# Reordering the projections of a fused attention and gated-expert kernel, with two transposes moved from TensorE to DMA

## The edit

Per tile, the units now run as KV, A, Q0, W0, W1, B, Q1, and the PSUM banks are dealt out anew. Stage d's normalisation moves into stage c, right behind W1: it is split into f16 halves in its own layout and both halves are transposed by DMA into the layout that A and the router read; the gated products likewise, ahead of B. The twelve f32 TensorE transposes of a tile are gone. The residual x1 is copied by DMA within SBUF to a buffer of its own, in which the second residual is added and from which the result is stored. A half tile's queries go to DRAM in one DMA and come back stacked in three, instead of twelve DMAs between SBUF buffers. The list of its own for the last three iterations is dropped. The key and value weights are loaded and prepared ahead of the query weights.

```diff
-LINEAR = ((("Q0", "a"), ("KV", "a"), ("W0", "c")),
-          (("Q1", "a"), ("B0", "d"), ("W1", "c")),
-          (("A", "d"), ("B1", "d")))
+LINEAR = ((("KV", "a"), ("W0", "c"), ("B1", "d")),
+          (("A", "d"), ("W1", "c"), ("Q1", "a")),
+          (("Q0", "a"), ("B0", "d")))
+UNITS = ("KV", "A", "Q0", "W0", "W1", "B", "Q1")
-TURN_AT = {8: "X0", 9: "X1", 14: "S", 27: "z", 37: "m", 50: "k"}
+TURN_AT = {9: "S", 23: "m", 50: "k"}
...
-            def turn_blocks(i, name, src, first):
-                b, use = turn_at(i, name)
-                pe.wait_ge(turn_free[b], use)
-                for j in range(4):
-                    t = pe.transpose(turn[b][:, j * P:(j + 1) * P], src[:, (first + j) * P:(first + j + 1) * P], ident[:, :])
-                t.then_inc(turn_ready[b], 1)
...
+            def turn_parts(hi, lo, count, parts, dst, turned_sem):
+                sp.wait_ge(hi, count)
+                sp.sem_inc(sync_at, 1)
+                sp.wait_ge(lo, count)
+                sp.sem_inc(sync_at, 1)
+                for src, to in zip(parts, dst):
+                    sp.dma_start_transpose(to[:, :, :], src).then_inc(turned_sem, 16)
...
+            def copy_x1(i, tile):
+                sp.wait_ge(*emptied(i - 1, "W1"))
+                sp.sem_inc(sync_at, 1)
+                if not isinstance(tile, int) or tile > 0:
+                    sp.wait_ge(out_stored, 16 * tile)
+                sp.sem_inc(sync_at, 1)
+                sp.dma_start(x1_kept[:, :], x1[:, :]).then_inc(x1_copied, 16)
...
+            def write_queries(i, tile, h):
...
+                sp.dma_start(q_kept[h].rearrange("s j d g t -> (j d) s (g t)"),
+                             qf[:, :, 4 * h:4 * h + 4, :].rearrange("p s g t -> p s (g t)")).then_inc(q_written[h], 16)
+            def stack_queries(tile, h):
...
+                for slot, part in enumerate((0, 1, 0)):
+                    sp.dma_start(qt[DH * slot:DH * (slot + 1), :, 4 * h:4 * h + 4, :],
+                                 q_kept[h, part].rearrange("j d g t -> d j g t")).then_inc(q_stacked[h], 16)
...
+            def x1_high(i, on):
+                act.wait_ge(ln_done[1], on["c"] + 1)
...
+                act.activation(x1_parts[0], x1_norm[:, :], ACT.Copy).then_inc(x1_hi, 1)
+            def x1_low(on):
+                dve.wait_ge(x1_hi, on["c"] + 1)
+                dve.tensor_tensor(x1_parts[1], x1_norm[:, :], x1_parts[0], ALU.subtract).then_inc(x1_lo, 1)
+            def gated_low(on):
+                dve.wait_ge(z_hi, on["d"] + 1)
+                dve.tensor_tensor(z_parts[1], z_gated[:, :, :].rearrange("p e r -> p (e r)"), z_parts[0], ALU.subtract).then_inc(z_lo, 1)
...
-            def tail_iteration(i):
...
```

More of the change, by code:

```diff
@@ L165, in xattn_ffn_kernel @@
         xn_h, xn_l = (xn[:, n, :].bitcast(F16) for n in range(2))
-        qf_h, qf_l = (sb(f"qf_{p}", [P, KV_HEADS, P], F16) for p in "hl")
+        qf = sb("qf", [P, 2, KV_HEADS, P], F16)
+        qf_h, qf_l = (qf[:, n, :, :] for n in range(2))
+        q_kept = nc.dram_tensor("q_kept", [2, 2, GROUP, DH, GROUP, P], F16, kind="Internal").ap()
         qt = sb("qt", [STACK, GROUP, KV_HEADS, P], F16)
@@ L195, in xattn_ffn_kernel @@
         x1 = spare[WO].rearrange("p b n -> p (b n)")
-        x1_norm = xn[:, :, :].rearrange("p s n -> p (s n)")
+        x1_kept, x1_norm = sb("x1_kept", [P, D]), sb("x1_norm", [P, D])
+        x1_parts = [sb(f"x1_{p}", [P, D], F16)[:, :] for p in "hl"]
+        z_parts = [sb(f"z_{p}", [P, Z], F16)[:, :] for p in "hl"]
         x1t_h, x1t_l = (spare[WA][:, n, :].bitcast(F16).rearrange("p (k t) -> p k t", k=KT) for n in range(2))
@@ L245, in xattn_ffn_kernel @@
         ctx_hi, ctx_scaled, ctx_split = sem("ctx_hi"), sem("ctx_scaled"), sem("ctx_split")
-        q_hi = sem("q_hi")
+        q_hi = [sem(f"q_hi{n}") for n in range(2)]
         ctx_maxed, kv_maxed, kv_spreaded = sem("ctx_maxed"), sem("kv_maxed"), sem("kv_spreaded")
@@ L320, in turn_at @@
             return b, uses(TURNS[b], i, name)
-        def high_at(i, name):
-            b = bank_of(TURNS, name)
-            return b, uses(tuple(u for u in TURNS[b] if u[0] in HIGH_FIRST), i, name)
         def lin_at(i, name):
             b = bank_of(LINEAR, name)
[L329 to L332, removed]
+            return b, uses(LINEAR[b], i, name)
         def emptied(i, name):
@@ L346, in peaks @@
             return PEAKS.index(n) + 1
[L348 to L353, removed]
         def engine_loop(eng, iteration):
@@ L396, in store @@
                 sp.sem_inc(sync_at, 1)
-                sp.dma_start(out[on["d"]], residual(on["d"])[:, :]).then_inc(out_stored, 16)
+                sp.dma_start(out[on["d"]], x1_kept[:, :]).then_inc(out_stored, 16)
             def turn_probs(on, g):
@@ L410, in turn_probs @@
                 sp.dma_start_transpose(pt[:, par, :, :], p_split[par]).then_inc(pt_turned[par], 16)
[L412 to L427, removed]
+            def write_queries(i, tile, h):
+                if not isinstance(i, int) or i > 0:
+                    sp.wait_ge(q_stacked[h], 48 * tile)
+                sp.sem_inc(sync_at, 1)
+                sp.wait_ge(*emptied(i, f"Q{h}"))
+                sp.sem_inc(sync_at, 1)
+                sp.dma_start(q_kept[h].rearrange("s j d g t -> (j d) s (g t)"),
+                             qf[:, :, 4 * h:4 * h + 4, :].rearrange("p s g t -> p s (g t)")).then_inc(q_written[h], 16)
@@ new lines, in turn_parts, with turn_x @@
+            def turn_parts(hi, lo, count, parts, dst, turned_sem):
+                sp.wait_ge(hi, count)
+                sp.sem_inc(sync_at, 1)
+                sp.wait_ge(lo, count)
+                sp.sem_inc(sync_at, 1)
+                for src, to in zip(parts, dst):
+                    sp.dma_start_transpose(to[:, :, :], src).then_inc(turned_sem, 16)
+            def turn_x(i, tile):
+                if not at(tile, 0):
+                    b, use = lin_at(i - 1, "Q1")
+                    sp.wait_ge(lin_ready[b], use + 1)
+                sp.sem_inc(sync_at, 1)
+                turn_parts(xn_hi, xn_lo, tile + 1, (xn_h, xn_l), (xt_h, xt_l), xt_turned)
@@ L429, in iteration @@
+            def copy_x1(i, tile):
+                sp.wait_ge(*emptied(i - 1, "W1"))
+                sp.sem_inc(sync_at, 1)
+                if not isinstance(tile, int) or tile > 0:
+                    sp.wait_ge(out_stored, 16 * tile)
+                sp.sem_inc(sync_at, 1)
+                sp.dma_start(x1_kept[:, :], x1[:, :]).then_inc(x1_copied, 16)
             def iteration(i):
                 on = stages(i)
-                if at(i, FIRST):
-                    key_value_weights()
-                if "c" in on:
+                a, b, c, d, n = (s in on for s in "abcdn")
+                if c:
@@ L434, in iteration @@
                     if at(i, 2):
                         sp.wait_ge(w_lo[WQ], BLOCKS[WQ])
[L436 to L443, removed]
+                    else:
+                        sp.wait_ge(*emptied(i - 1, "W1"))
@@ L444, in iteration @@
+                    sp.dma_start(x_res[:, :], x[on["c"]]).then_inc(res_loaded, 16)
+                if a and not at(i, 0):
+                    turn_x(i, on["a"])
+                if d:
+                    copy_x1(i, on["d"])
                 turn_probs(on, 0)
-                if "b" in on:
-                    stack_queries(i, on, 1, 2)
+                if b:
+                    write_queries(i - 1, on["b"], 1)
                 turn_probs(on, 1)
-                if "c" in on:
-                    sp.wait_ge(o_hi, on["c"] + 1)
-                    sp.sem_inc(sync_at, 1)
[L451 to L464, removed]
+                if c:
+                    turn_parts(o_hi, o_lo, on["c"] + 1, on_parts, (ot_h, ot_l), ot_turned)
@@ new lines, in iteration @@
+                if b:
+                    stack_queries(on["b"], 1)
+                turn_probs(on, 2)
+                if d:
+                    if not at(i, 3):
+                        zb, zuse = lin_at(i - 1, "B1")
+                        sp.wait_ge(lin_ready[zb], zuse + 1)
+                    sp.sem_inc(sync_at, 1)
+                    turn_parts(z_hi, z_lo, on["d"] + 1, z_parts, (zt_h, zt_l), zt_turned)
+                turn_probs(on, 3)
+                if a:
+                    write_queries(i, on["a"], 0)
@@ L465, in iteration @@
+                more = n and (not isinstance(i, int) or i + 2 < TILES)
+                if at(i, FIRST):
+                    turn_x(i, 0)
+                if more:
                     sp.wait_ge(xn_lo, on["n"] + 1)
                     sp.sem_inc(sync_at, 1)
[L467 to L471, removed]
@@ L472, in iteration @@
-                    sp.dma_start_transpose(xt_l[:, :, :], xn_l).then_inc(xt_turned, 16)
-                if more:
                     sp.dma_start(x_in[:, :], x[i + 2]).then_inc(x_loaded, 16)
-                turn_probs(on, 3)
-                if "a" in on and not at(i, 0):
-                    stack_queries(i, on, 0, 1)
```

(124 more changed lines are left out.)

233 lines of the change are left out of this document (51 added, 182 removed).

## The computation

```
# x, ctx: (32, 128, 1024); 32 query heads in 8 groups of 4, head size 32; 64 experts of rank 8
Q = layernorm(x) @ Wq + bq ;  K = ctx @ Wk + bk ;  V = ctx @ Wv + bv
w = softmax(Q K^T / sqrt(32))            # per head, 128 keys; 4 query heads share a key head
x1 = x + (w V) @ Wo + bo
h  = layernorm(x1)                       # the second normalisation
scores = (h @ Wr^T) @ keys^T             # 64 experts; the 16 best, softmax over them -> gate
z  = h @ A^T                             # 512 = 64 experts x 8
out = x1 + 2 * ((z * gate) @ B^T)        # "gated products" = z * gate
```

## The kernel as it stood

| | before |
|---|---|
| median of 3 runs | 1564.44 us (1562.38 to 1566.63) |
| the profiled execution / its span | 1564.54 us / 1562.7 us |
| TensorE matmul busy | 1444.0 us, 92% |
| VectorE busy | 1017.7 us, 65% |
| ScalarE busy | 952.1 us, 61% |
| GpSimd busy | 597.3 us, 38% |
| DMA queue, share of 16 engines | 57.6%, 208.72 MB |

### Its profile

How to read it: one execution, slowest core, us unless ns; L and a number is a source line. 1 busy time by engine, 2 the same in 40 slices (tenths; PEclk the granted TensorE clock), 3 DMA queues, 4 the chain that set the end, 5 groups by cost and what they waited for, 6 DMA issues and landing times.

```text
span 1562.7 us, 44621 instructions
## 1 busy us (share of the span) xinstructions
PE 1444.0 (92%) x15807; PEld 967.7 (62%) x15807; DVE 1017.7 (65%) x2266; ACT 952.1 (61%) x2028; POOL 597.3 (38%) x573
## 2 busy tenths in 40 slices
PE   2556699999999999999999999999999999999877
PEld 2345466666666666666666666666666666666433
DVE  8766466766666766766666666766666666665553
ACT  4256866666666666666666666666666666666530
POOL 1124744344344334344344334344344344343320
PEclk9687899999999999999999999999999999999899
DMA  9444466665656665665666665655656565655440
GB/s 363 163 75 90 107 135 128 136 143 126 143 136 147 142 134 131 133 139 126 142 139 148 136 137 133 134 136 129 144 135 151 131 136 138 133 130 114 101 87 28
DMA packets 463515, 209.34 MB, mean 134 GB/s; under 512 B 420299, under 2 KB 445003, under 8 KB 461676
## 3 DMA queue, kind: packets, MB, share of 16 engines
q1 hardware_dynamic: 463468, 208.72, 57.6%
HBM read 66.01 MB, written 16.78 MB: 53 GB/s over the span
## 4 chain that ended last, share of the span: by engine, by line
PE 75%; DVE 6%; ACT 6%; SPq 5%; DMA 4%; issue 3%; POOL 2%; ACTq 0%; DVEq 0%; POOLq 0%
PE lin L525 42%; PE lin L540 20%; PE scores L627 3%; DMA pt<-wkv_raw 3%; PE turn L507 2%; ACT wkv_raw L1248 2%; DVE amax L723 2%; SPq L426 2%; PE pv L643 1%; PE pv L644 1%; PE pv L645 1%; POOL wkv_raw L1429 1%; SPq L410 1%; PE lin L537 1%; ACT wkv_raw L1234 1%
## 5 line engine op out<-in xcount | busy, mean ns | idle before, releaser
L1429 POOL TENSOR_TENSOR wkv_raw<-wkv_raw 128x512 f16<-128x512 f32 x256 | 307.7, 1202 | 682.8 <-ACT wkv_raw L1234 682.8
L1248 ACT ACTIVATE wkv_raw<-scores,exp_bias,exp_scale 128x128 f32<-128x128 f32 x1024 | 384.7, 456 | 23.9
L540 PE MATMUL lin<-xt_h,wq_space 128*128 128x128 f16 x4096 | 383.2, 222 | 0.9 <-DVE wq_space L755 0.9
L540 PE MATMUL lin<-xt_l,wq_space 128*128 128x128 f16 x2048 | 369.3, 222 | 0.0
L525 PE MATMUL lin<-wo_space,wkv_raw 128*128 128x512 f16 x1536 | 363.2, 380 | 4.0 <-DMA wkv_raw<-on_l 4.0
L540 PEld LDWEIGHTS lin<-xt_h,wq_space 128*128 128x128 f16 x4096 | 321.3, 99 | 1.8 <-DVE wq_space L755 1.2
L525 PEld LDWEIGHTS lin<-wo_space,wkv_raw 128*128 128x128 f16 x1536 | 141.2, 97 | 149.8 <-DMA wkv_raw<-on_l 4.6
L1243 ACT ACTIVATE exp_bias<-score_max,exp_minus 128x4 f32<-128x4 f32 x256 | 74.7, 292 | 242.1 <-DVE score_max L869 234.4
L540 PEld LDWEIGHTS lin<-xt_l,wq_space 128*128 128x128 f16 x2048 | 203.4, 99 | 0.0
L869 DVE TENSOR_REDUCE score_max<-scores 128x4 f32<-128x512 f32 x256 | 174.8, 683 | 31.7 <-PE scores L627 31.5
L525 PE MATMUL lin<-b_space 128*128 128x512 f16 x768 | 188.3, 384 | 1.4 <-DVE b_space L858 1.4
(11 more groups left out here) (143 smaller groups left out, 2463.3 us busy)
## 6 DMA issues: line engine op xcount, KB each, us to landing
x_in<-x SPq DMA_DIRECT2D x32, 512.0 KB, 4.0
ctx_raw<-ctx_t SPq DMA_DIRECT2D x32, 512.0 KB, 3.8
qt<-qf_h SPq DMA_DIRECT2D x512, 32.0 KB, 1.9
wq_space<-x SPq DMA_DIRECT2D x31, 512.0 KB, 3.5
out<-wo_space SPq DMA_DIRECT2D x31, 512.0 KB, 2.9
qt<-qf_l SPq DMA_DIRECT2D x256, 32.0 KB, 2.4
wq_space<-wq SPq DMA_DIRECT2D x4, 1024.0 KB, 9.7
wo_space<-wo SPq DMA_DIRECT2D x4, 1024.0 KB, 9.8
```

Of the source, the lines that this page charges most:

```text
L540: m = pe.matmul(dst, w[:, KT * h + n, e * P:(e + 1) * P], t[:, n, :], start=False, stop=(n == KT - 1 and p == 2))
L1248: e = act.activation(probs[:, g % 2, head], scores[g % 2][:, head], ACT.Exp, bias=exp_bias[:, g % 2, j:j + 1], scale=exp_scale[:, 0:1])
L1429: pool.tensor_tensor(p_l[par], probs[:, par, :], p_h[par], ALU.subtract).then_inc(p_lo, 1)
```

## Forecast, written ahead of the run

The prediction took TensorE to bound the steady loop: 1564 us, less 40 for the transposes, plus 12 for waits in the loop and 8 for the last tiles, gives 1544 us; range 1524 to 1576 with 8 chances in 10.

## Measured

New time over old: 1.019, so slower.

The changed kernel takes 1593.78 us (median of 4 runs, 1592.78 to 1597.94) against 1565.54 us of the kernel before on the same chip: the ratio is 1.019, with a 95% interval of 1.0175 to 1.0206. So it takes longer, by 1.9%, clear of the noise; whether by 2% the interval leaves open. Yet TensorE is busy for 1408.5 us and not for 1444.0. The profiled execution has a span of 1596.1 us, 33.4 us more than before.

A forecast was written before the change was run, and what follows sets the result against it.

The forecast's parts named there:

- twelve transposes to leave it: Steady loop: twelve f32 transposes per tile leave TensorE, saving 1.3 us per tile, 40 us over 30 tiles.
- a wait put at 0.4 us per tile: At W0, moved from step 40 to step 24: TensorE waits for its DMA transposes or bank, 12 us in all.
- the limit by the sum of their work: Loop: ScalarE and VectorE trade three split steps, DMA gains four transposes and a copy per tile; none becomes the limit.
- The strongest way to the other side: Loop: VectorE's and SyncE's lists make W0 or B wait 1.5 us per tile, 45 us; 1577 us; slower 0.22.
- The end: Last tiles: their own order is lost and two more DMA transposes with splits are waited out, about 8 us more.
- The start: Start of the run: taken as even, with no time added or saved.

## Looking back

### Why the prediction was wrong

The main cause of the slowdown is the order of VectorE's list under the new order of units. The changed kernel puts the output's low half, the router's top-k, the first normalisation, the context's maximum, the keys and values and the gates all behind the scores of step 14, and what stands last there comes too late for TensorE. Five entries of the lists were then moved, with no work added or dropped: TensorE's small product that spreads the maxima of keys and values from step 23 to 28, the context's maximum and the row maxima of two head groups earlier in VectorE's list, and the exponentials of one group earlier in ScalarE's. With that the changed kernel took 1531.26 us, 2.3% less than the kernel before, where as it stood it took 1593.78, 1.9% more. The loop from tile 4 to tile 29 took 1065.5 us so, 1113.5 in the changed kernel and 1101.7 before; the end stayed at 140.0 us, 14.0 longer than before, so that part has other causes.

- The prediction took TensorE to bound the loop, and twelve transposes to leave it, 1.3 us per tile and 40 us in all: right, and a little small. Where nothing waited any more, a tile took 42.6 us against 44.1 before.
- The step that failed is a wait put at 0.4 us per tile, 12 us in all. The prediction looked for it at the output projection W0 (its DMA transposes, and the bank that VectorE must empty of keys and values behind the top-k). It named that list but not the instruction that ends it: TensorE waited in every tile, 46.4 us in 26 tiles or 1.78 us each, at the small product at step 23 that needs the maxima of keys and values. The prediction has a tile 0.9 us shorter, net; measured, it was some 0.4 us longer (44.54 against 44.1 us).
- The prediction said that neither VectorE and ScalarE nor the DMA engines become the limit by the sum of their work. That was true and beside the point. VectorE was busy 31.89 of 46.50 us, but in the crowded stretch it had over 8 us of work on end while TensorE had under 7 us to do. Where the order alone was repaired in part, the wait moved on: with the product at step 28 instead of 23, TensorE waited at step 39, for the probabilities of one head group, 1.09 us per tile (1575.96 us); with that group's row maximum earlier as well, at the bank of W0 and at the next head group (1572.71 us), where two VectorE instructions beside GpSimd stood in the chain that took 3.0 us together, 1.5 more than with the product at step 28 alone. With the router's top-k behind the maxima, and the product left at step 23, both waits stood and the kernel took 1626.51 us. Only when the crowd was spread over stretches in which VectorE had waited did it go.
- The strongest way to the other side was that the lists of VectorE and SyncE make W0 or B wait 1.5 us per tile, 1577 us in all, within a chance of 22% for slower. Its size and VectorE's list were near the truth; the place was not, as neither W0 nor B waited in the loop, and its end and start were too short.
- The end was put at 8 us more: it was 14.0. The mechanism, two more DMA transposes with their splits where nothing covers them, is in the chain. That the last head's values stood behind a waiting A was not counted: undoing that in part took 4.4 us off the end in the trace, with no clear gain in time. Nor was the clock: behind the last tile's low half the mean granted clock of TensorE was 0.81, and 0.95 before.
- The start was taken as even: it was 7.6 us longer, up to tile 4. With the five entries moved it was 11.6 us shorter than before, so the order of the lists is in this as well; what the earlier loading of the key and value weights costs was not tried.
- DMA was not it: with the residual copied a second time the DMA share in the loop rose from 0.76 to 0.81 and the time did not move beyond its interval (ratio 1.0198 against 1.019), and with the five entries moved the loop ran at a DMA share of 0.80 with 0.2 us of waits.

### What to carry to other kernels

When a unit moves to an earlier step, list for each helper engine what now stands between the last input it waits for and the step that needs its result, and add that up; a busy share of 69% over the period says nothing about a stretch of 8 us. A wait that vanishes when one instruction is moved may open at the next consumer of the same list, so follow the list to its idle stretch and move work there. The row of waits names the small product that stood still; the chain behind it names the list. After each move, compare the length of the same instruction between the runs: a move can also bring it beside another engine's work that lengthens it.

### What the runs showed of the hardware

Tiny VectorE instructions grew long beside GpSimd. The scale of the keys and values, 128x3 elements, took 0.17 us in the kernel before, 1.30 us in the changed one and 1.83 us with the product at step 28 and one row maximum earlier; the gate, 128x64, took 0.21, 0.22 and 1.18 us in the same three. VectorE and GpSimd in that third kernel (start us, us, line, operation):

```profile
740.40 1.18 DVE L966 SCALAR_TENSOR_TENSOR gate<-struck,gate_exp 128x64 f32<-128x64 f32 x1
745.47 1.83 DVE L894 TENSOR_SCALAR kv_low<-kv_max_all 128x3 f32<-128x3 f32 x1
```

```profile
740.01 1.48 POOL L1328 TENSOR_TENSOR wkv_raw<-wkv_raw 128x512 f16<-128x512 f32 x1 [4.18 <-ACT wkv_raw L1160]
745.15 2.12 POOL L1353 TENSOR_TENSOR xn<-x_in,xn 128x1024 f16<-128x1024 f32 x1 [3.65 <-ACT xn L1249]
```

The scale starts at 745.47 and ends at 747.30, GpSimd's instruction at 747.27; the gate starts at 740.40 and ends at 741.58, GpSimd's at 741.49. So each ended when GpSimd's did, and such an overlap costs VectorE up to 1.7 us in a crowded stretch. Where five entries had been moved, the gate (756.85) stood clear of GpSimd, whose next instruction began at 757.59, and took 0.22 us again. Not all that stands beside GpSimd grows: in the changed kernel the maximum over 128x384 elements of PSUM began at 756.74, behind GpSimd's 2.13 us instruction of 756.47, and took 0.54 us, as before (0.55). This was read from the traces; no run took GpSimd's instruction away. It explains little of the wait at step 23: of the work ahead of it in the changed kernel, the first normalisation took 1.04 us, beside GpSimd, and 0.81 at the start of the run (8.89), with GpSimd idle, which is 0.23 of the 1.77 us that TensorE stood; the kernel before shows the same 1.05 us without that wait.

The Trainium skill's page "SBUF — State Buffer", section "Who interferes with whom", says that VectorE's second pair of ports is shared with GpSimd as an exclusive lock: of two instructions that need it, the one issued first has it for its whole length, and the other is fully blocked. For the scale and the gate the trace agrees: the scale, issued 0.32 us behind GpSimd's instruction, took 1.83 us where it took 0.17 in the kernel before with GpSimd idle, with the ends 0.03 us apart.
